# A graph layer and a two-of-eight expert layer in one kernel: scale chain without the biases, statistics and masks re-dealt, gathers ahead of additions, masks two tiles ahead

## The chip, the cores and the metric
One core of a Trainium2 chip. The metric is device time in microseconds of one launch. The engines are TensorE (PE, with PEld for its weight loads), VectorE (DVE), ScalarE (ACT), GpSimd (POOL) and SyncE (SP); DMAs are issued from SP's, ACT's and POOL's queues.

## The reference, cut to what matters
With N = 4096 rows, D = 256 columns, an integer adjacency matrix of 4096 x 4096 and E = 8 experts:

```
z    = layernorm(x)
mask = (adj > 0);  deg = rowsum(mask)
agg  = mask @ z / max(deg, 1)
out  = concat(z @ W_self + b_self, agg @ W_nb + b_nb) @ W_comb + b_comb
x    = x + relu(out)
t    = layernorm(x)
logits = t @ Wg + bg;  top 2 of 8, softmax over the two
x    = x + sum over the two of w_e * (gelu(t @ W1[e] + b1[e]) @ W2[e] + b2[e])
```

The adjacency matrix is 64 MB of int32 and is by far the largest thing that is read.

## The kernel before, in words
The rows are 32 tiles of 128. The kernel folds W_self and W_nb into W_comb, so that z needs one product with a folded weight of 256 x 512: its halves are the neighbour rows and the self rows. The neighbour rows are what the mask multiplies. Numbers are split into a high and a low half of 16 bits; PE multiplies both, so a "high half" and a "low half" of the same data are made one after the other, usually the high one by ScalarE and the low one by VectorE, which needs the high one. Scales of powers of two for the split come from the maxima of the data.

There is no scheduler. Each engine has its own list, written out in program order, and semaphores tie the lists together; an instruction that waits holds up everything behind it on its engine or queue. The stages, in order:

*The front.* SP and ACT issue loads of weights and x. VectorE makes statistics of four tiles at a time (`stats`); POOL takes the power (`rstd`), and ScalarE (first 8 tiles) or POOL (the others) normalise. PE folds the weights; VectorE takes maxima (`fold_max`, one for the gate's weights at line 841); PE spreads them by a product with ones (line 1202); VectorE makes the scales `scw` (lines 852 to 857); ScalarE and VectorE split the folded weights (`wf`). VectorE also spreads the two bias columns over 128 columns each (`bbig`, line 844), and PE multiplies them with W_comb into the constant row (line 1209). Before the maximum of the gate's weights, VectorE waits for three loads on one semaphore: the gate's weights and both bias columns.

*The row products.* 16 pairs of tiles (`PAIRS`, line 1229 on PE). For a pair PE needs its transposed high and low halves (made five pairs ahead, `AHEAD`), makes the neighbour rows and the self rows; ScalarE writes the neighbours' high half (`z_hi`, line 694) and the self rows (line 696), VectorE the low half (`z_lo`, line 876). PE's pair i waits for the low half and the self rows of pair i - 2. Between the pairs stand statistics of later tiles and the masks of the first tiles (`MASKS` gives the pair after which each is made; `HELD` = 4 are transposed at once).

*Loads and masks of the adjacency.* A tile is 128 rows of 16 KB, in two halves. SP loads the one (`load_adj`, 8 DMAs of 128 KB, line 439); POOL gathers the other (`gather`, 2 indirect DMAs, line 559). `stage` has two slots for each half. VectorE turns SP's half into a mask (`masks`, line 818), ScalarE the gathered half (line 667); the next load into a slot waits for the mask that read it (`s_mD`, `s_mA`). `mask` has two buffers, `maskT` four. VectorE transposes a tile's mask (line 825) when both halves are there and writes `maskT`, which PE reads (lines 1220, 1221). A mask waits for the transposition of the tile two before it.

*The tile loop.* Every engine runs `main_step(t)` for t = 0 to 31 and some more. PE: sums of the neighbours of tile t (64 products), then transposes the normalised rows of tile t - 2 (line 1264, which waits for VectorE's low half at line 909) and the gate's product. VectorE: the tile t - 3 is read from PE's bank (from line 899), normalised rows of tile t - 4 (lines 894, 909), statistics, the mask and the transposition of tile t, and then, in every fourth step each, the experts' maxima (`expert_max`), scales, low halves (`expert_lo`, line 967), the choice of experts (`choose`) and the slots. The low halves and the choice are in the same step (t = 5, 9, 13, ...). ScalarE: copies and casts of earlier tiles, the mask of tile t, and in the same every fourth step the high halves of an expert's weights (`expert_hi`, line 722). POOL: a power per tile, the gather of tile t + 2 and the dispatch of rows to experts.

*SP's list in the loop.* `load_adj(t)` for all t in order; behind tiles 3, 7, 11, ... stands `load_expert(k)`, two DMAs of 256 KB into one buffer, which wait until the low halves of expert k - 1 have been made (`s_el`).

*The experts.* Rows gathered by expert, two products each, results scattered, then added to x. The change touches nothing there.

Of the kernel before, what the change touches and what calls it, by code (L numbers as in the profile page):

```python
# [6 lines left out]
ALU = mybir.AluOpType  # L7
# [9 lines left out]
P = 128  # L17
# [6 lines left out]
def gnn_moe_kernel(nc, x, adj, W_self, b_self, W_nb, b_nb, W_comb, b_comb, Wg, bg, W1, b1, W2, b2, out):  # L24
# [7 lines left out]
    N, D = x.shape  # L32
    E, _, H = W1.shape
    NT = N // P
    B = 4
    NG = NT // B
# [35 lines left out]
    with ExitStack() as ctx:  # L72
# [3 lines left out]
        def sem(name):  # L76
            return ctx.enter_context(nc.semaphore(name))
# [186 lines left out]

        s_w, s_small, s_bc, s_b12 = sem("weights_loaded"), sem("small_loaded"), sem("rows_of_biases_loaded"), sem("expert_biases_loaded")
        s_x = [sem("x0_loaded"), sem("x1_loaded"), sem("x2_loaded"), sem("x4_loaded"), sem("x6_loaded")]
# [112 lines left out]

        MASKS, HELD = (0, 2, 5, 8, 11, 13), 4  # L380
        FIRST = len(MASKS)

# [38 lines left out]
        def _(sp):  # L421
            for w, m in enumerate((W_self, W_nb)):
                sp.dma_start(wraw[:, w], m.rearrange("(t p) n -> p t n", p=P)).then_inc(s_w, 16)
            for i in range(3):
                load_x(sp, i, (0, 1))
            sp.dma_start(wg_f[:, :, :], Wg.rearrange("(t p) n -> p t n", p=P)).then_inc(s_small, 16)
            for w, b_ in enumerate((b_self, b_nb)):
                sp.dma_start(bcol[:, w, :], b_.rearrange("(t p) -> p t", p=P), allow_slow_non_contiguous=True).then_inc(s_small, 16)
            for i in range(3, len(XCUT) - 1):
                load_x(sp, i, (0, 1))  # L430

# [91 lines left out]
        def _(pool):  # L523
# [68 lines left out]
            for k in range(NG):  # L592
                rstd(k)
                if k == 1:
                    gather(0)
                if k >= OWN // B:
                    pool.wait_ge(s_nb, k + 1)
                    for t in range(B * k, B * k + B):
                        normalise(t)
                if k in (3, 5, 6):  # L600
                    gather((3, 5, 6).index(k) + 1)
            pool.dma_start(b1c[:, :, :], b1.rearrange("e (t p) -> p e t", p=P), allow_slow_non_contiguous=True).then_inc(s_b12, 16)
            self_and_const(0)
            self_and_const(1)
            gather(4)
            self_and_const(2)
            self_and_const(3)
            gather(5)
            self_and_const(4)
            self_and_const(5)  # L610
            gather(6)
            self_and_const(6)
            gather(7)
            self_and_const(7)
# [3 lines left out]
            for s in range(GATE_STEPS + 1):  # L618
# [9 lines left out]
                if PL + 2 <= s < NT:  # L628
                    pool.wait_ge(s_lgp, s - PL - 1)
                if FIRST <= s < NT - 2:  # L630
                    gather(s + 2)
                for _ in range(1 if s < NT - 2 else 2):
                    if sent < B * ((s - SLOT + (s == LAST_POWERS - 1)) // B + 1):
                        dispatch(sent)
                        sent += 1
# [15 lines left out]
        def _(act):  # L651
# [51 lines left out]
            def main_step(t, u, known):  # L703
# [65 lines left out]
        def _(dve):  # L769
# [68 lines left out]
            stats(2)  # L838
            dve.wait_ge(s_small, 16 * 3)
            dve.wait_ge(s_idt, 4)  # L840
            v.tensor_reduce(fmx[:, 1:2], wg_f[:, :, :].rearrange("p t n -> p (t n)"), AX.X, ALU.max, apply_absolute_value=True).then_inc(s_fmx, 1)
            for w in range(2):
                for t in range(KT):
                    v.tensor_scalar(bbig[:, w, t, :], ones[:, :], bcol[:, w, t:t + 1], None, ALU.mult).then_inc(s_bb, 1)
# [11 lines left out]
            v.tensor_scalar(scw[:, 2:4], fp2[:, :], 2.0 ** -14 / XS, None, ALU.mult).then_inc(s_scw, 1)  # L856
            v.tensor_scalar(scw[:, 4:5], fin[:, 0:1], 2.0 ** 14 * XS * UNIT, None, ALU.mult).then_inc(s_scw, 1)
            dve.wait_ge(s_scw, 3)
            v.tensor_scalar(wg_s[:, 0], wg_f[:, :, :], scw[:, 1:2], None, ALU.mult).then_inc(s_wf, 1)
            dve.wait_ge(s_wf, 1)  # L860
            v.scalar_tensor_tensor(wg_s[:, 1], wg_f[:, :, :], scw[:, 1:2], wg_s[:, 0], ALU.mult, ALU.subtract).then_inc(s_wf, 1)
            for t in range(KT):
                dve.wait_ge(s_wfh, t + 1)
                v.scalar_tensor_tensor(wf[:, 1, t, :], fold[t][:, :], scw[:, 0:1], wf[:, 0, t, :], ALU.mult, ALU.subtract).then_inc(s_wf, 1)
            for i in range(2, AHEAD):
                zt_lo(i)
            def const_row():
                dve.wait_ge(s_bc, 32)
                dve.wait_ge(s_cp, 1)
                v.tensor_tensor(const_bc[:, :], cbank[:, 0:D], const_bc[:, :], ALU.add).then_inc(s_cb, 1)  # L870

            for i in range(PAIRS):
                if i in (0, 2, 4, 6):
                    stats(NG // 2 + i // 2)
                dve.wait_ge(s_uh, i + 1)
# [4 lines left out]
                if i in MASKS:  # L880
                    t = MASKS.index(i)
                    masks(t, t, t)
                    if t < HELD:
                        mask_transpose(t, t, t)
                if i == 1:
                    const_row()

            def main_step(t, u, known):
# [22 lines left out]
                if live(known, X1):  # L911
# [247 lines left out]
        def _(pe):  # L1159
# [47 lines left out]
            for w in range(2):  # L1207
                for kt in range(KT):
                    last = mm(cbank[:, 0:D], bbig[:, w, kt, :], wraw[:, 2 + w, kt, :],
                              start=(w + kt == 0), stop=(w + kt == KT))  # L1210
            last.then_inc(s_cp, 1)
            z_transpose(4)

# [64 lines left out]
            for i in range(PAIRS):  # L1278
# [97 lines left out]
```

## Time and profile before

| | |
|---|---|
| median of 3 runs | 518.41 us (515.45 to 519.13) |
| the profiled execution | 517.82 us, its span 516.0 us |
| mean granted TensorE clock | 0.927 |
| PE, PEld busy | 437.2, 382.3 us |
| DVE, ACT, POOL busy | 392.8, 242.4, 317.9 us |
| HBM read, written | 96.52, 26.93 MB |

Times in the rows are us from the start of the span. A row of the timeline has its start, its length, the engine, the line, the operation, what it writes and reads, and in square brackets how long the engine was idle before it and what ended that. SPq is SP's queue: its rows are the time of issuing, not of the transfer. A granted clock of 1.00 is 2.4 GHz, 0.50 is 1.2 GHz.

### The profile page before, as it was taken

The page shows a single profiled execution, that of the slowest core. Times are in us where ns is not written, and L with a number is a line of the kernel's source. Part 1 is how long each engine was busy: PE and PEld are TensorE (multiplying, and loading weights), DVE is VectorE, ACT ScalarE, POOL GpSimd, SP SyncE. Part 2 cuts the span into 40 slices and gives each one's busy share as a digit, 9 for nine tenths or more (in the row PEclk, how much of TensorE's full clock was granted, in tenths as well). Part 3 has the DMA queues.
Part 4 walks back from the last instruction along what each step waited for, and adds up shares of the span by engine and source line. Part 5 has one row for each costly group of instructions (what it writes and reads, how often), then busy time and mean ns, then how long its engine had stood idle before and what let it go on. Part 6 is the DMA issues. An engine that isn't in the chain of part 4 may idle for free.

```text
span 516.0 us, 12758 instructions
## 1 busy us (share of the span) xinstructions
PE 437.2 (85%) x4130; PEld 382.3 (74%) x4130; DVE 392.8 (76%) x1186; ACT 242.4 (47%) x371; POOL 317.9 (62%) x314
## 2 busy tenths in 40 slices
PE   4499397999999999999799896992899999997720
PEld 3389385888888888888688785782689999986610
DVE  3689365167789998997977978977778878779982
ACT  2356354303434444343434423323388888886630
POOL 2756399601435677775666757375777877774570
PEclk9879788999999999999899999796899999999975
DMA  8996829901899999999999999488675555598665
GB/s 265 229 262 200 239 52 269 252 2 48 249 294 273 302 338 283 313 290 312 308 290 295 297 298 292 146 245 266 234 225 179 181 174 171 172 329 345 198 214 163
DMA packets 49168, 122.47 MB, mean 237 GB/s; under 512 B 11081, under 2 KB 20173, under 8 KB 48080
## 3 DMA queue, kind: packets, MB, share of 16 engines
q1 hardware_dynamic: 31632, 68.29, 45.4%
q0 software_dynamic: 16080, 50.49, 31.8%
q10 hardware_dynamic: 1392, 2.88, 2.0%
q8 instruction: 35, 0.57, 0.5%
q14 instruction: 29, 0.24, 0.1%
HBM read 96.52 MB, written 26.93 MB: 239 GB/s over the span
## 4 chain that ended last, share of the span: by engine, by line
PE 27%; DVE 23%; DMA 17%; issue 15%; POOL 9%; ACT 4%; DVEq 3%; SPq 1%; POOLq 0%; ACTq 0%
DMA stage<-in_adj_dram,gidx 13%; PE bank L1220 11%; PE bank L1221 11%; DVE rows L1108 5%; ACT mask L667 3%; PE bank L1229 3%; DMA bcol<-in_L_gnn_b_nb_dram 3%; POOL stage L559 2%; DVE stage L1114 2%; DVEq L391 2%; POOL dispatched L570 2%; DVE gate L1122 1%; DVE x_sb L1138 1%; DMA maskT<-pair_out 1%; DVE maskT L825 1%
## 5 line engine op out<-in xcount | busy, mean ns | idle before, releaser
L1220 PE MATMUL bank<-z_flat,maskT 128*128 128x257 f16 x1024 | 231.0, 277 | 0.0
L1221 PE MATMUL bank<-z_lo,maskT 128*128 128x256 f16 x1024 | 230.8, 276 | 0.0
L642 POOL DMA_INDIRECT pair_out<-rows,enum x78 | 89.7, 1150 | 37.4 <-issue 20.3
L1220 PEld LDWEIGHTS bank<-z_flat,maskT 128*128 128x128 fp8e4 x1024 | 101.4, 99 | 13.3
L1221 PEld LDWEIGHTS bank<-z_lo,maskT 128*128 128x128 fp8e4 x1024 | 101.3, 99 | 12.6
L559 POOL DMA_INDIRECT stage<-in_adj_dram,gidx x64 | 67.0, 1048 | 49.4 <-PE bank L1229 27.3
L570 POOL DMA_INDIRECT dispatched<-rows,slot x64 | 69.6, 1088 | 26.7 <-issue 16.7
L667 ACT ACTIVATE mask<-stage,m 128x2048 fp8e4<-128x2048 int32 x32 | 64.1, 2003 | 42.7 <-DMA stage<-in_adj_dram,gidx 42.7
L1322 PE MATMUL bank<-stage,w 128*128 128x256 f16 x468 | 58.9, 277 | 5.6 <-DVE stage L1100 5.4
L626 POOL TENSOR_TENSOR rs<-ve,mhalf 128x1 f32<-128x1 f32 x32 | 35.0, 1093 | 43.5 <-DVE ve L919 43.0
L1342 PE MATMUL bank<-w,stage 128*128 x468 | 57.6, 273 | 2.7 <-DVE stage L1114 2.6
L1229 PE MATMUL bank<-wf,w 128*128 128x256 f16 x384 | 49.5, 292 | 12.0 <-DVE z_lo L876 11.8
L1229 PEld LDWEIGHTS bank<-wf,w 128*128 128x128 f16 x384 | 39.9, 105 | 19.7 <-issue 12.7
L1322 PEld LDWEIGHTS bank<-stage,w 128*128 x468 | 44.4, 99 | 12.0 <-issue 6.8
L1342 PEld LDWEIGHTS bank<-w,stage 128*128 128x128 f16 x468 | 44.7, 98 | 9.7 <-issue 3.7
L825 DVE STREAM_TRANSPOSE maskT<-mask 128x1024 uint32<-128x1024 uint32 x32 | 39.9, 1245 | 14.4 <-ACT mask L667 12.1
L709 ACT COPY xT<-bank 128x512 f16<-128x512 f16 x32 | 18.6, 581 | 68.6 <-PE bank L1229 58.7
L713 ACT CAST rows<-xh 128x256 f16<-128x256 f32 x32 | 13.0, 405 | 74.2 <-DVE xh L894 74.0
L818 DVE TENSOR_SCALAR mask<-stage 128x2048 fp8e4<-128x2048 int32 x32 | 43.6, 1364 | 5.1 <-DMA stage<-in_adj_dram 5.0
L747 ACT ACTIVATE stage<-bank,b1c,sc 128x256 f32<-128x256 f32 x78 | 41.8, 559 | 11.8 <-PE bank L1322 11.0
L736 ACT ACTIVATE rows<-rows,gate 128x256 f32<-128x256 f32 x78 | 35.4, 500 | 19.1 <-DVE rows L1108 18.9
L1100 DVE COPY stage<-bank 128x1024 f16<-128x1024 f16 x39 | 27.0, 691 | 21.2 <-PE bank L1322 18.2
(179 smaller groups left out, 597.0 us busy)
## 6 DMA issues: line engine op xcount, KB each, us to landing
stage<-in_adj_dram SPq DMA_DIRECT2D x256, 128.0 KB
stage<-dispatched SPq DMA_DIRECT2D x39, 260.0 KB
wst<-in_L_ffn_W_dram SPq DMA_DIRECT2D x16, 256.0 KB, 10.2
z_lo<-pair_out SPq DMA_DIRECT2D x4, 1024.0 KB, 6.3
dispatched<-pad SPq DMA_DIRECT2D x15, 260.0 KB, 5.2
out_dram<-x_sb SPq DMA_DIRECT2D x28, 128.0 KB
maskT<-pair_out SPq DMA_DIRECT2D x3, 1024.0 KB, 8.8
x_sb<-in_x_dram ACTq DMA_DIRECT2D x6, 256.0 KB, 10.2
```

The costliest lines, as they stand in the source:

```text
L559: gp.indirect_dma_start(out=stage[:, s, b - 2, :], out_offset=None, in_=adj_q[:, :], in_offset=bass.IndirectOffsetOnAxis(ap=gidx[:, 0:1], ...
L570: gp.indirect_dma_start(out=xs_dram[:, :], out_offset=bass.IndirectOffsetOnAxis(ap=slot[:, t, c:c + 1], axis=0), in_=rows_f[:, t, :], in_o ...
L642: gp.indirect_dma_start(out=yp_dram[:, :], out_offset=bass.IndirectOffsetOnAxis(ap=enum[:, a, s:s + 1], axis=0), in_=ysb[:, a, s, :], in_o ...
L667: sc.activation(mask[:, u % 2, 2:4, :], stage[:, s], ACT.Sigmoid, bias=m100[:, 0:1], scale=200.0, saturate=False).then_inc(s_mA, 1)
L747: sc.activation(ehid[:, u % 2, h, :], hps[2 * (u % 2) + h][:, 0:TT], ACT.Gelu, bias=b1c[:, bass.ds(ex, 1), h], scale=sc1[:, bass.ds(ex, 1) ...
L818: v.tensor_scalar(mask[:, u % 2, 0:2, :], stage[:, s], 0.0, None, ALU.is_gt, saturate=False).then_inc(s_mD, 1)
L825: v.transpose(maskT32[u % 4], mask32[u % 2]).then_inc(s_T, 1)
L1220: mm(acc[u % 2][:, 0:D + 1], a, z_hi[:, i, :], start=(i == 0), stop=False)
L1221: last = mm(acc[u % 2][:, 0:D], a, z_lo[:, i, :], start=False, stop=(i == NT - 1))
L1229: last = mm(out_, lhs(xp * KT + kt), w(wp, kt), start=(first and n == 0), stop=(final and n == 3 * KT - 1))
L1322: last = mm(hps[2 * r + h][:, 0:TT], w, exT[:, r, (xp * KT + kt) * TT:(xp * KT + kt + 1) * TT], start=(n == 0), stop=(n == 3 * KT - 1))
L1342: last = mm(fold[r][:, s * H:s * H + H], ehl[:, r, xp, kt, s * P:s * P + P], w, start=(n == 0), stop=(n == 3 * KT - 1))
```

## The change
Six edits:
- The gate weights' load goes behind the first block of x instead of behind the third; the bias columns' loads go last, on a semaphore of their own.
- VectorE takes all maxima of the folded weights without waiting for the biases; statistics of tiles 12 to 15 come after the split of the weights; the bias columns are spread in pair 1, the constant row is added in pair 4 and PE's product of the biases comes after pair 3.
- Statistics of the four last groups stand ahead of pairs 0, 1, 2 and 4 (before: 0, 2, 4, 6); masks behind pairs 3, 5, 7, 9, 11 and 13 (before: 0, 2, 5, 8, 11, 13), and each of the first four transpositions behind the pair of the next mask instead of its own.
- POOL's gathers of tiles 2 and 3 stand behind groups 6 and 7 (before: 5 and 6), those of tiles 4 to 7 ahead of one or two additions of self rows that stood ahead of them.
- In the loop VectorE and ScalarE make the mask of tile t + 2 in step t, on VectorE behind the transposition of tile t.
- POOL gathers tile t + 4 in step t, and dispatches two tiles a step from step 28 instead of 30.

```diff
-        MASKS, HELD = (0, 2, 5, 8, 11, 13), 4
-        FIRST = len(MASKS)
+        MASKS, HELD, MADE = (3, 5, 7, 9, 11, 13), 4, 2
+        STATS = {0: 4, 1: 5, 2: 6, 4: 7}
...
# SP
-            for i in range(3):
+            load_x(sp, 0, (0, 1))
+            sp.dma_start(wg_f[:, :, :], Wg.rearrange("(t p) n -> p t n", p=P)).then_inc(s_small, 16)
+            for i in range(1, len(XCUT) - 1):
                 load_x(sp, i, (0, 1))
-            sp.dma_start(wg_f[:, :, :], Wg.rearrange("(t p) n -> p t n", p=P)).then_inc(s_small, 16)
...
-                sp.dma_start(bcol[:, w, :], ...).then_inc(s_small, 16)
-            for i in range(3, len(XCUT) - 1):
-                load_x(sp, i, (0, 1))
+                sp.dma_start(bcol[:, w, :], ...).then_inc(s_bcol, 16)
...
# POOL
-                if k in (3, 5, 6):
-                    gather((3, 5, 6).index(k) + 1)
+                if k in (3, 6, 7):
+                    gather((3, 6, 7).index(k) + 1)
...
             self_and_const(0)
+            gather(4)
             self_and_const(1)
-            gather(4)
             self_and_const(2)
+            gather(5)
             self_and_const(3)
-            gather(5)
+            gather(6)
             self_and_const(4)
             self_and_const(5)
-            gather(6)
+            gather(7)
             self_and_const(6)
-            gather(7)
             self_and_const(7)
...
-                if FIRST <= s < NT - 2:
-                    gather(s + 2)
-                for _ in range(1 if s < NT - 2 else 2):
+                if HELD <= s < NT - 2 - MADE:
+                    gather(s + 2 + MADE)
+                for _ in range(1 if s < NT - 2 - MADE else 2):
...
# ScalarE, main_step
-                if live(known, 0) and known >= FIRST:
-                    masks(t, u, known)
+                if HELD <= known < NT - MADE:
+                    masks(t + MADE, u + MADE, known + MADE)
...
# VectorE, front
-            dve.wait_ge(s_small, 16 * 3)
-            dve.wait_ge(s_idt, 4)
+            fold_max(0)
+            dve.wait_ge(s_small, 16)
             v.tensor_reduce(fmx[:, 1:2], wg_f...)
-            for w in range(2):
-                for t in range(KT):
-                    v.tensor_scalar(bbig[:, w, t, :], ...)
-            fold_max(0)
-            stats(3)
             fold_max(1)
             zt_lo(0)
-            zt_lo(1)
...
+            zt_lo(1)
             dve.wait_ge(s_scw, 3)
...
             for i in range(2, AHEAD):
                 zt_lo(i)
+            stats(3)
...
# VectorE, pairs
-                if i in (0, 2, 4, 6):
-                    stats(NG // 2 + i // 2)
+                if i in STATS:
+                    stats(STATS[i])
...
                 if i in MASKS:
                     t = MASKS.index(i)
+                    if 0 < t <= HELD:
+                        mask_transpose(t - 1, t - 1, t - 1)
                     masks(t, t, t)
-                    if t < HELD:
-                        mask_transpose(t, t, t)
                 if i == 1:
+                    biases()
+                if i == 4:
                     const_row()
...
# VectorE, main_step
-                if FIRST <= known < NT:
-                    masks(t, u, known)
                 if HELD <= known < NT:
                     mask_transpose(t, u, known)
+                if HELD <= known < NT - MADE:
+                    masks(t + MADE, u + MADE, known + MADE)
...
# PE
-            z_transpose(0)
-            z_transpose(1)
+            for i in range(3):
+                z_transpose(i)
             pe.wait_ge(s_fmx, 3)
...
-            z_transpose(2)
-            z_transpose(3)
-            pe.wait_ge(s_bb, 2 * KT)
-            pe.wait_ge(s_scw, 1)
-            for w in range(2): ...
-            z_transpose(4)
+            for i in range(3, AHEAD):
+                z_transpose(i)
...
+                if i == 3:
+                    const_product()
```

## Rows read from the trace of the kernel before

**Rows 1.** Busy us (and instructions) of each engine by stage.

```profile
core 0: us, PE busy (x) PEld busy (x) DVE busy (x) ACT busy (x) POOL busy (x), PEclk, DMA share, GB/s
...
30.60:95.30 64.70, 52.70 (x431) 44.85 (x429) 40.52 (x78) 35.50 (x49) 47.36 (x43) 0.86 0.73 204
95.30:147.00 51.70, 51.70 (x503) 46.30 (x501) 33.28 (x96) 12.17 (x18) 13.54 (x13) 1.00 0.48 141
147.00:203.00 56.00, 56.00 (x565) 50.25 (x563) 51.57 (x172) 23.46 (x27) 36.87 (x35) 1.00 1.01 299
203.00:350.00 147.00, 134.95 (x1308) 118.00 (x1305) 124.29 (x440) 54.41 (x61) 97.18 (x90) 0.95 0.97 282
```

**Rows 2.** PE's waits over the span: total us, times, longest.

```profile
PE bank L1264 <- DVE rows L909: 15.5, 8, 4.7
PE bank L1229 <- DVE z_lo L876: 11.8, 2, 8.2
```

**Rows 3.** Timeline of the front: start, us, engine, line, operation.

```profile
18.99 0.17 DVE L841 TENSOR_REDUCE fmx<-wg_f 128x1 bf16<-128x16 f32 x1 [3.13 <-DMA bcol<-in_L_gnn_b_nb_dram]
...
22.87 0.69 DVE L834 TENSOR_REDUCE fmx<-bank 128x1 bf16<-128x512 f32 x1
23.62 0.19 PE L1202 MATMUL bank<-fmx,ones 128*128 128x3 bf16 x1 [7.10 <-DVE fmx L834]
...
26.24 3.75 PE L1209 MATMUL bank<-w 128*128 128x256 f32 x8 [0.58 <-DVE scw L857]
...
30.63 3.15 PE L1229 MATMUL bank<-wf,w 128*128 128x256 f16 x24
```

**Rows 4.** Timeline of the row products: POOL, gathers, ScalarE's masks 2 and 4.

```profile
41.89 1.01 POOL L549 TENSOR_TENSOR rs<-ve,mhalf 128x4 f32<-128x4 f32 x1 [3.01 <-DVE ve L784]
...
47.99 0.94 POOL L559 DMA_INDIRECT stage<-in_adj_dram,gidx  x1 [0.30 <-issue]
...
57.77 2.00 ACT L667 ACTIVATE mask<-stage,m 128x2048 fp8e4<-128x2048 int32 x1 [7.50 <-DMA stage<-in_adj_dram,gidx]
...
75.09 0.95 POOL L559 DMA_INDIRECT stage<-in_adj_dram,gidx  x1 [0.30 <-issue]
...
84.11 2.00 ACT L667 ACTIVATE mask<-stage,m 128x2048 fp8e4<-128x2048 int32 x1 [4.78 <-DMA stage<-in_adj_dram,gidx]
...
95.28 0.27 PE L1220 MATMUL bank<-z_flat,maskT 128*128 128x257 f16 x1
```

**Rows 5.** Timeline of VectorE, reading of PE's sums in steps 9, 10, 14, 29.

```profile
146.06 0.22 DVE L899 TENSOR_SCALAR sdeg<-bank,scw 128x1 f32<-128x1 f32 x1 [0.50 <-PE bank L1221]
...
156.39 0.21 DVE L899 TENSOR_SCALAR sdeg<-bank,scw 128x1 f32<-128x1 f32 x1
...
187.08 0.21 DVE L899 TENSOR_SCALAR sdeg<-bank,scw 128x1 f32<-128x1 f32 x1
...
309.33 0.20 DVE L899 TENSOR_SCALAR sdeg<-bank,scw 128x1 f32<-128x1 f32 x1
```

**Rows 6.** Timeline of ScalarE and VectorE, steps 21 and 22.

```profile
245.86 1.32 ACT L722 ACTIVATE w<-wst,s 128x512 f16<-128x512 f32 x2
...
246.04 1.25 DVE L825 STREAM_TRANSPOSE maskT<-mask 128x1024 uint32<-128x1024 uint32 x1 [0.37 <-ACT mask L667]
247.21 1.41 DVE L967 SCALAR_TENSOR_TENSOR w<-wst,s,w 128x512 f16<-128x512 f32 x2
...
254.79 1.23 DVE L818 TENSOR_SCALAR mask<-stage 128x2048 fp8e4<-128x2048 int32 x1
```

**Rows 7.** SP's issues, VectorE's mask of tile 20, landing of experts' weights (L445).

```profile
149.98 4.05 SPq L439 DMA_DIRECT2D stage<-in_adj_dram  x8
154.08 0.94 SPq L445 DMA_DIRECT2D wst<-in_L_ffn_W_dram  x2
...
222.46 27.70 SPq L439 DMA_DIRECT2D stage<-in_adj_dram  x32
...
237.28 1.23 DVE L818 TENSOR_SCALAR mask<-stage 128x2048 fp8e4<-128x2048 int32 x1 [1.93 <-DMA stage<-in_adj_dram]
...
DMA to landing us min/median/max: 2.8/10.2/13.3
```

More of the change, by code:

```diff
@@ L262, in gnn_moe_kernel @@
         maskT8 = [maskT[:, i].rearrange("p (k m e) -> p k m e", k=NG, e=B) for i in range(4)]
-        s_w, s_small, s_bc, s_b12 = sem("weights_loaded"), sem("small_loaded"), sem("rows_of_biases_loaded"), sem("expert_biases_loaded")
+        s_w, s_small, s_bcol, s_bc, s_b12 = sem("weights_loaded"), sem("small_loaded"), sem("bias_columns_loaded"), sem("rows_of_biases_loaded"), sem("expert_biases_loaded")
         s_x = [sem("x0_loaded"), sem("x1_loaded"), sem("x2_loaded"), sem("x4_loaded"), sem("x6_loaded")]
@@ L423, in _ @@
                 sp.dma_start(wraw[:, w], m.rearrange("(t p) n -> p t n", p=P)).then_inc(s_w, 16)
-            for i in range(3):
+            load_x(sp, 0, (0, 1))
+            sp.dma_start(wg_f[:, :, :], Wg.rearrange("(t p) n -> p t n", p=P)).then_inc(s_small, 16)
+            for i in range(1, len(XCUT) - 1):
                 load_x(sp, i, (0, 1))
-            sp.dma_start(wg_f[:, :, :], Wg.rearrange("(t p) n -> p t n", p=P)).then_inc(s_small, 16)
             for w, b_ in enumerate((b_self, b_nb)):
-                sp.dma_start(bcol[:, w, :], b_.rearrange("(t p) -> p t", p=P), allow_slow_non_contiguous=True).then_inc(s_small, 16)
-            for i in range(3, len(XCUT) - 1):
-                load_x(sp, i, (0, 1))
+                sp.dma_start(bcol[:, w, :], b_.rearrange("(t p) -> p t", p=P), allow_slow_non_contiguous=True).then_inc(s_bcol, 16)
             def load_adj(t):
@@ L838, in _ @@
             stats(2)
-            dve.wait_ge(s_small, 16 * 3)
-            dve.wait_ge(s_idt, 4)
+            fold_max(0)
+            dve.wait_ge(s_small, 16)
             v.tensor_reduce(fmx[:, 1:2], wg_f[:, :, :].rearrange("p t n -> p (t n)"), AX.X, ALU.max, apply_absolute_value=True).then_inc(s_fmx, 1)
-            for w in range(2):
-                for t in range(KT):
-                    v.tensor_scalar(bbig[:, w, t, :], ones[:, :], bcol[:, w, t:t + 1], None, ALU.mult).then_inc(s_bb, 1)
-            fold_max(0)
-            stats(3)
             fold_max(1)
             zt_lo(0)
-            zt_lo(1)
             dve.wait_ge(s_fmr, 1)
@@ L864, in _, with biases @@
                 v.scalar_tensor_tensor(wf[:, 1, t, :], fold[t][:, :], scw[:, 0:1], wf[:, 0, t, :], ALU.mult, ALU.subtract).then_inc(s_wf, 1)
+            dve.wait_ge(s_idt, 4)
             for i in range(2, AHEAD):
                 zt_lo(i)
+            stats(3)
+            def biases():
+                dve.wait_ge(s_bcol, 32)
+                for w in range(2):
+                    for t in range(KT):
+                        v.tensor_scalar(bbig[:, w, t, :], ones[:, :], bcol[:, w, t:t + 1], None, ALU.mult).then_inc(s_bb, 1)
             def const_row():
@@ L1202, in _, with const_product @@
             mm(fms, ones[:, :], fmx[:, 0:3], start=True, stop=True).then_inc(s_fmr, 1)
-            z_transpose(2)
-            z_transpose(3)
-            pe.wait_ge(s_bb, 2 * KT)
-            pe.wait_ge(s_scw, 1)
[L1207 to L1211, printed above, removed]
-            z_transpose(4)
+            for i in range(3, AHEAD):
+                z_transpose(i)
+            def const_product():
+                pe.wait_ge(s_bb, 2 * KT)
+                for w in range(2):
+                    for kt in range(KT):
+                        last = mm(cbank[:, 0:D], bbig[:, w, kt, :], wraw[:, 2 + w, kt, :],
+                                  start=(w + kt == 0), stop=(w + kt == KT))
+                last.then_inc(s_cp, 1)
             def neighbours(u, half, first):
```

## The prediction
> **What bounds the kernel now.** I read the table of stages first, then PE's waits, then the timeline of each stage. The stages [rows 1] differ in their limit. From 30.6 to 95.3 us (the row products) PE is busy 52.7 of 64.7 us and its granted clock falls to 0.86; the DMA engines are busy 0.73 of the time. From 95.3 to 147 PE is never idle while the DMA share is 0.48. From 147 on the DMA share is 1.01 at 299 GB/s, and from 203 to 350 PE loses 12 us. PE's two large waits [rows 2] say on whom: 11.8 us in the row products on the low halves of the neighbour rows, and 15.5 us in the tile loop on the low halves of the normalised rows, which VectorE writes at the start of its step. So in the loop PE is held by VectorE's step, and I look at what holds that.
>
> **The front: scales of the folded weights.** VectorE is free at 15.86 (18.99 less its wait of 3.13) and stands there for the bias columns; the product of the maxima runs at 23.62 and the first row product at 30.63 [rows 3]. Without the bias wait the queue is two maxima of 0.69, the gate's maximum of 0.17 and one low half of 0.7, so the product of the maxima can run at 15.86 + 2.25 = 18.1, 5.5 us earlier. The gate weights now go ahead of most of x. What their small packets delay x by, the trace does not show apart: between nothing and 1 us (three such small loads stand behind the whole wait of 3.13); I take nothing, since they need to land only by 16. The bias product of 3.75 us [rows 3] leaves the place ahead of the first row product and stands behind the fourth pair: no work saved, but 2 us more of the start. First row product at about 23.2, 7.4 earlier. This reaches the end only as far as the loads of the next stage let it.
>
> **The row products.** Pairs take 3.15 us each [rows 3], so PE alone would be done at 23.2 + 16 x 3.15 + 3.75 = 77.4. What ends last is a chain of masks and gathers: a gather into a stage half needs ScalarE's mask of two tiles before. Now the gather of tile 2 is issued up to 48.9 and its mask waits 7.5 us, to 57.77; the gather of tile 4 has its second half issued at 75.09, behind two additions and a mask that comes late in the list, lands for the mask at 84.11, and the tile loop starts 11.2 us after that mask starts, at 95.28 [rows 4].
> After the change the gather of tile 2 stands behind group 6's rows instead of group 5's. Statistics come pair by pair, so GpSimd works the groups back to back; a group with the gather behind it takes 41.89 to 48.93, 7.0 us [rows 4]. Four groups of 4.6 and the gather of tile 1 (2.4), from statistics of group 3 at about 27.5 (weights split at 23, three low halves, four tiles of statistics), put it at 48, with shorter groups at 44; I take 46.5, where it is now. Mask 2 then ends at 59.8 as now. It no longer blocks pair 6 but pair 8, and VectorE's transposition stands one mask later, so it waits for nothing. The gather of tile 4 follows at 60, its second half at 62, lands 9.0 later as now (75.09 to 84.11), at 71, and with the same 11.2 us the loop starts at 82.3: **13 us earlier**. Bounds: 77.4 (PE alone, 18 earlier), and, if one wait of 7.5 comes back, 90 (6 earlier). The additions behind the gathers are GpSimd work that nobody reads before the loop's third step: nothing. The four bias copies and the constant row on VectorE lie under PE's pairs: nothing; without that cover they cost some 1.5 us.
>
> **The tile loop.** Here each queue has to be read. VectorE's step pattern repeats every four tiles and takes 187.08 - 156.39 = 30.7 us with no wait in it; five such groups are 153.5, but steps 9 to 29 take 309.33 - 146.06 = 163.3 [rows 5]. The other 9.8 are waits for loads and for ScalarE's masks. Two steps ahead, the transposition finds its mask ready; that wait goes. Two new ones come.
> First, ScalarE's mask of tile t+2 overwrites the buffer of tile t, so it starts behind VectorE's transposition, and the expert's high halves stand behind it on ScalarE. In every fourth step VectorE goes from the transposition straight to the low halves, which need them: now they start at once (246.04 + 1.25, then 247.21) [rows 6]. After: mask 2.00 [rows 4] plus 1.32 for the high halves, less VectorE's own mask of 1.23 [rows 6], so 2.1 us in each group.
> Second, SP's queue. It is one list: loads of tile 4k+3, then the next expert's weights, which wait for the last expert's low halves (step 4k+1), then tile 4k+4. Now the loads of tile 4k+4 are released by a mask in step 4k+2, behind that wait. With masks two ahead they would be released in step 4k, but the weights' wait holds them to the end of the low halves in step 4k+1; and they are needed in step 4k+2 instead of 4k+4. What remains is 248.62 to 254.79, plus the transposition now ahead of the mask, 6.2 + 1.25 = 7.4 us [rows 6]. What is needed: issuing the weights (0.94) and eight loads (4.05) and the smallest landing time seen, 2.8, make 7.8 [rows 7], a stall of 0.4 at least. At most: such a half landed 14.8 us after its release (222.46 to 237.28), which with the weights is a stall of 8.3 [rows 7]. Between them: weights 0.52 MB, half a tile 1.05 and the neighbour's gather 1.05 at 299 GB/s [rows 1] take 8.8, with 2.8 for landing 11.6, a stall of 4.2. I take that: the transfers do share the engines, but after a pause in SP's queue no backlog stands before them. VectorE stands in its mask then, and behind it the next step's low halves, which PE waits for [rows 2].
> A group becomes 30.7 + 2.1 + 4.2 = 37.0; five are 185.0 against 163.3, 21.7 more. Steps 30 and 31 have no mask (2 x 1.23 less). **The loop becomes 19 us longer**; by the bounds, from 2 shorter to 40 longer. The pause also empties the DMA engines for part of each group, so the bandwidth limit is no longer what ends the steps.
> The loads as such do not get faster by being asked for earlier: the DMA share is at 1.01 already [rows 1]. The Trainium skill, page "DMA: Bandwidth & Descriptors", section "Issuing engines are not separate DMA queues", says the same of the engines: whoever issues, transfers run on the same sixteen. By that rule alone the loop would gain nothing and lose nothing, 505 us; the trace agrees as to the share.
> After the loop (350 us on) nothing is changed but dispatches going out in twos two steps earlier: nothing.
>
> **Sum.** The profiled execution took 517.8 us (span 516.0). 517.8 - 13 + 19 = 524. The median of the runs stands 0.6 above it; I leave that in the rounding. Under 1% cannot be told from no change here, so faster means below 513.2 and slower above 523.6.
>
> **The rivals.**
> *The loads are in time* (faster side). If the eight loads land in 7.8 us, the group is 30.7 + 2.1 + 0.4 = 33.2, five are 166, less 2.5: the loop is as long as now and the front's 13 us stay: 505. For it: in the pause the engines have little to do. Against it: gathers and dispatches share them, and the tiles that waited on SP now (as at 237.28 [rows 7]) are exactly those behind an expert's weights. It decides where the stall is below 2.0 us per group (5 x (32.8 + 2.0) is 174, 11 more than now, less 2.5 and 13). Chance 0.2.
> *Everything waited for comes back.* Both new waits hide and VectorE's 9.8 us of waiting and with them most of PE's 15.5 us [rows 2] go: 517.8 - 13 - 11 = 494. Against it: the order of SP's list is fixed in the code. The Trainium skill, same page, section "Rules for kernel authors", advises to issue a transfer early and wait late; by it this case would be the result. Here the early issue is stopped in the queue, so chance 0.08.
> *The loads are later still*, as under today's full load: stall 6.5, group 39.3, five 196.5, loop 31 longer: 536. Chance 0.12.
> *The front gives only 6 us*, because the gather of tile 2 slips behind group 6 or a mask waits again, with the loop as forecast: 531. Chance 0.1.
>
> **How the numbers follow.** The forecast, front earlier and loop longer by more, has 0.5; with 3 us of doubt in the front and 1.4 us per group in the stall it reaches from 514 to 533, somewhat more of it above 523.6 than below. Faster: the first two rivals, less their upper edge, 0.25. Same: the lower part of the forecast, 0.23. Slower: its upper part and the last two rivals, 0.52. A range from 502 to 538 leaves out the second rival and the edges of the others. The time is 524.
>
> **What would show it.** The product of the maxima near 18 and the first row product near 23; the first product of the tile loop near 82 (wrong front if above 88). In the loop, VectorE's low halves of the expert idle about 2 us on ScalarE in each group; VectorE's masks of tiles 8, 12, 16 and so on wait on SP's loads, where now only late ones do; SP's queue shows the weights' wait in every group; DMA share below 1 from 147 on; group period near 37. If the group stays at 33 or less, the stall was mis-sized and the kernel is faster; if the loop starts at 82 and ends less than 255 us later, the forecast is wrong.

## The result and the profile after

The changed kernel takes **540.8 us** (median of 10 runs, 538.65 to 545.37) against 518.77 (512.9 to 521.4) for the kernel before: a ratio of 1.0466, interval 1.0413 to 1.0519. The forecast was 524 with a range of 502 to 538: the direction was right, the size too small. The single trace of each kernel is one execution: that of the changed kernel has a span of 539.3 us, 23.3 more than that of the kernel before.

Stages first, at the windows of [rows 1] (us busy, number of instructions, granted clock, DMA share, GB/s):

```profile
core 0: us, PE busy (x) PEld busy (x) DVE busy (x) ACT busy (x) POOL busy (x), PEclk, DMA share, GB/s
...
30.60:95.30 64.70, 60.53 (x530) 53.42 (x529) 46.83 (x85) 34.95 (x48) 53.50 (x52) 0.97 0.81 224
95.30:147.00 51.70, 47.99 (x459) 41.95 (x457) 35.04 (x93) 17.47 (x18) 13.39 (x16) 0.97 0.69 193
147.00:203.00 56.00, 48.22 (x445) 40.76 (x443) 40.21 (x142) 18.12 (x22) 27.39 (x27) 0.91 0.92 257
203.00:350.00 147.00, 121.59 (x1137) 103.42 (x1135) 111.39 (x380) 48.67 (x54) 79.58 (x78) 0.93 0.84 240
```

The window of the row products is better used: PE is busy 60.5 us where it had 52.7, and the loop now starts inside it. From 147 us on every engine does less in the same time, and the DMA share there is 0.92 and 0.84 instead of 1.01 and 0.97: the transfers no longer fill their engines. The waits say what took their place (total us, times, longest):

```profile
ACT mask L667 <- DVE maskT L825: 83.0, 24, 6.4
...
DVE mask L818 <- DMA stage<-in_adj_dram: 40.9, 10, 8.9
PE bank L1270 <- DVE rows L915: 38.5, 12, 6.0
...
DVE w L973 <- ACT w L722: 14.1, 7, 2.2
...
PE bank L1235 <- DVE z_lo L880: 2.1, 1, 2.1
```

and of SP's queue alone (L445 is the weights' wait):

```profile
SPq L445 <- DVE w L973: 110.8, 7, 24.9
SPq L439 <- DVE mask L818: 81.6, 18, 22.4
```

The same two waits in the kernel before, of SP's queue at the weights and of VectorE's masks:

```profile
SPq L445 <- DVE w L967: 27.5, 1, 27.5
...
DVE mask L818 <- DMA stage<-in_adj_dram: 5.0, 4, 1.9
```

These read from the bottom up. SP's list stands 110.8 us at the experts' weights, seven times, where it stood once. VectorE's masks wait 40.9 us for the tiles behind them (5.0 before). VectorE's low halves wait for ScalarE 7 times 2.0 (no such wait before). PE, which depends on VectorE's next step, waits 38.5 where [rows 2] have 15.5. The largest line, ScalarE's masks behind the transposition (83.0), is a second candidate; experiment 3 tests it.

**Where the 23.3 us lie.** VectorE's reading of PE's sums in steps 9, 29 and 34, as in [rows 5]:

```profile
141.50 0.21 DVE L905 TENSOR_SCALAR sdeg<-bank,scw 128x1 f32<-128x1 f32 x1
...
331.06 0.21 DVE L905 TENSOR_SCALAR sdeg<-bank,scw 128x1 f32<-128x1 f32 x1
...
371.11 0.21 DVE L905 TENSOR_SCALAR sdeg<-bank,scw 128x1 f32<-128x1 f32 x1
```

| stretch | before | after | difference | forecast |
|---|---|---|---|---|
| start to the first product of the loop | 95.28 | 81.64 | -13.6 | -13 |
| from there to step 9 | 50.8 | 59.9 | +9.1 | 0 |
| steps 9 to 29, five groups | 163.3 | 189.6 | +26.3 | +21.7 |
| steps 29 to 34 | 40.9 | 40.1 | -0.8 | -2.5 |
| step 34 to the end | 165.8 | 168.2 | +2.4 | 0 |

(Step 34 is VectorE's last reading, 350.2 us before.) In the last stretch only dispatches moved; in experiments 1, 9 and 10 below it takes 167.6, 166.8 and 166.0, so it varies by more than 1 us between traces, and no run isolates the 2.4.

**One hold in full**, step 5 into step 6, the worst of them. Timeline of VectorE and SP's queue:

```profile
110.11 1.41 DVE L973 SCALAR_TENSOR_TENSOR w<-wst,s,w 128x512 f16<-128x512 f32 x2 [1.98 <-ACT w L722]
111.55 0.90 SPq L445 DMA_DIRECT2D wst<-in_L_ffn_W_dram  x2
...
112.49 24.11 SPq L439 DMA_DIRECT2D stage<-in_adj_dram  x32
...
124.52 1.23 DVE L818 TENSOR_SCALAR mask<-stage 128x2048 fp8e4<-128x2048 int32 x1 [8.92 <-DMA stage<-in_adj_dram]
```

The low halves start 1.98 us late because ScalarE made a mask first. At their end SP is let go: weights at 111.55, the loads of tile 8 from 112.49 (the first eight of the thirty-two). VectorE wants that tile at 115.6 and has it at 124.5, 13.0 us after the low halves ended.

**The front.** VectorE's third block of statistics, the product of the maxima, the first row product, and the first product of the loop:

```profile
16.61 1.40 DVE L775 BATCH_NORM_STATS2 st<-x_sb 128x6 f32<-128x256 f32 x4 [0.82 <-DMA x_sb<-in_x_dram]
...
20.10 0.18 PE L1208 MATMUL bank<-fmx,ones 128*128 128x3 bf16 x1 [1.08 <-DVE fmx L834]
...
24.81 5.00 PE L1235 MATMUL bank<-wf,w 128*128 128x256 f16 x24 [0.94 <-DVE wf L859]
...
81.64 0.27 PE L1226 MATMUL bank<-z_flat,maskT 128*128 128x257 f16 x1
```

The first row product is 5.8 us earlier than at [rows 3], not 7.4, and the loop starts 13.6 earlier all the same. The start of the loop differs between executions, though: in experiment 2, whose lists are those of the kernel before up to there, it is 90.74 and not 95.28, and in the ten traces with this new front (this one and experiments 1, 3 to 9 and 11) it lies between 80.46 and 82.99. The times are the safer measure of the front (experiment 1).

### The profile page after: what moved, and what is told of

It reads as the page before. It is cut to its first block, busy times and chain, and to the rows that moved or that the text cites. A ratio compares the mean times of both kernels' runs of the same rounds, so it can differ in the third digit from the quotient of the medians.

```text
span 539.3 us, 12757 instructions
## 1 busy us (share of the span) xinstructions
PE 446.6 (83%) x4130; PEld 383.9 (71%) x4130; DVE 395.2 (73%) x1186; ACT 242.5 (45%) x371; POOL 302.8 (56%) x314
## 4 chain that ended last, share of the span: by engine, by line
DVE 31%; PE 26%; DMA 16%; issue 11%; SPq 6%; POOL 4%; ACT 4%; DVEq 1%; POOLq 0%; ACTq 0%
DMA stage<-in_adj_dram 9%; PE bank L1330 7%; PE bank L1350 7%; SPq L439 5%; DVE maskT L825 4%; PE bank L1226 3%; PE bank L1227 3%; DMA stage<-in_adj_dram,gidx 3%; DVE mask L818 3%; PE bank L1317 3%; PE bank L1235 2%; DMA x_sb<-in_x_dram 2%; DVE w L973 2%; POOL rows L583 2%; DVE xh L910 2%
## 5 line engine op out<-in xcount | busy, mean ns | idle before, releaser
L1226 PE MATMUL bank<-z_flat,maskT 128*128 128x257 f16 x1024 | 238.1, 282 | 0.0
L1227 PE MATMUL bank<-z_lo,maskT 128*128 128x256 f16 x1024 | 237.7, 281 | 0.0
L559 POOL DMA_INDIRECT stage<-in_adj_dram,gidx x64 | 69.2, 1082 | 81.2 <-ACT mask L667 61.3
L1226 PEld LDWEIGHTS bank<-z_flat,maskT 128*128 128x128 fp8e4 x1024 | 103.2, 101 | 15.0
L1227 PEld LDWEIGHTS bank<-z_lo,maskT 128*128 128x128 fp8e4 x1024 | 103.0, 101 | 14.3
L818 DVE TENSOR_SCALAR mask<-stage 128x2048 fp8e4<-128x2048 int32 x32 | 46.9, 1465 | 44.5 <-DMA stage<-in_adj_dram 40.9
L1350 PE MATMUL bank<-w,stage 128*128 x468 | 60.1, 280 | 2.7 <-DVE stage L1120 2.7
L1235 PE MATMUL bank<-wf,w 128*128 128x256 f16 x384 | 47.9, 287 | 5.1 <-DVE z_lo L880 2.1
L626 POOL TENSOR_TENSOR rs<-ve,mhalf 128x1 f32<-128x1 f32 x32 | 20.0, 625 | 55.3 <-DVE ve L925 55.1
L747 ACT ACTIVATE stage<-bank,b1c,sc 128x256 f32<-128x256 f32 x78 | 42.1, 560 | 15.4 <-PE bank L1330 13.1
L1235 PEld LDWEIGHTS bank<-wf,w 128*128 128x128 f16 x384 | 39.2, 103 | 12.3 <-issue 4.6
L1270 PE MATMUL bank<-ident,rows 128*128 128x128 f16 x128 | 13.2, 229 | 38.6 <-DVE rows L915 38.5
```

The lines of the kernel that those rows point to most:

```text
L559: gp.indirect_dma_start(out=stage[:, s, b - 2, :], out_offset=None, in_=adj_q[:, :], in_offset=bass.IndirectOffsetOnAxis(ap=gidx[:, 0:1], ...
L747: sc.activation(ehid[:, u % 2, h, :], hps[2 * (u % 2) + h][:, 0:TT], ACT.Gelu, bias=b1c[:, bass.ds(ex, 1), h], scale=sc1[:, bass.ds(ex, 1) ...
L818: v.tensor_scalar(mask[:, u % 2, 0:2, :], stage[:, s], 0.0, None, ALU.is_gt, saturate=False).then_inc(s_mD, 1)
L1226: mm(acc[u % 2][:, 0:D + 1], a, z_hi[:, i, :], start=(i == 0), stop=False)
L1227: last = mm(acc[u % 2][:, 0:D], a, z_lo[:, i, :], start=False, stop=(i == NT - 1))
L1235: last = mm(out_, lhs(xp * KT + kt), w(wp, kt), start=(first and n == 0), stop=(final and n == 3 * KT - 1))
```

## The experiments

Each ran beside the kernel before, which took 518.8 us in the session of experiments 1 to 4, 515.4 in that of 5 to 8 and 516.2 in that of 9 to 11; so across sessions the ratios are to be compared, not the times. "Loop of before" means masks, gathers and transpositions in the loop as they were. The last two columns are of one trace each.

| | edit | us (median) | ratio and interval | step 9 | steps 9 to 29 |
|---|---|---|---|---|---|
| change | | 540.8 | 1.047 [1.041, 1.052] | 141.5 | 189.6 |
| 1 | new front, loop of before | 505.7 | 0.977 [0.968, 0.986] | 132.8 | 163.7 |
| 2 | front of before, new loop | 549.2 | 1.064 [1.053, 1.074] | 150.2 | 189.4 |
| 3 | weights two tiles later in SP's list | 511.7 | 0.988 [0.979, 0.996] | 132.6 | 169.8 |
| 4 | high halves ahead of the mask | 528.8 | 1.024 [1.015, 1.033] | 136.7 | 180.1 |
| 5 | 3 and 4 | 506.2 | 0.984 [0.976, 0.992] | 132.9 | 165.0 |
| 6 | masks one step ahead, not two | 507.2 | 0.986 [0.976, 0.995] | 133.8 | 165.1 |
| 7 | 1, with a hold of that kind in each group of SP's list | 544.3 | 1.054 [1.046, 1.063] | 133.4 | 198.1 |
| 8 | 6 and 3 and 4 | 550.0 | 1.065 [1.054, 1.076] | 137.5 | 206.3 |
| 9 | one load of weights moved | 531.8 | 1.032 [1.029, 1.035] | 131.8 | 188.2 |
| 10 | 1, gate's weights behind x | 503.2 | 0.977 [0.973, 0.981] | 130.5 | 163.6 |
| 11 | 6 and 4 | 509.0 | 0.985 [0.982, 0.988] | 132.3 | 169.4 |

**1 and 2. The two halves of the change alone.**

```diff
# 1: the loop of before
-        MASKS, HELD, MADE = (3, 5, 7, 9, 11, 13), 4, 2
+        MASKS, HELD = (3, 5, 7, 9, 11, 13), 4
+        FIRST = len(MASKS)
...
-                if HELD <= known < NT - MADE:
-                    masks(t + MADE, u + MADE, known + MADE)
+                if FIRST <= known < NT:
+                    masks(t, u, known)
# 2: the kernel before with its loop edited the other way round
```

> The changed front and row products with the loop of before (masks and gathers as before). Theory Q (the loss is made in the loop, by SP's list and by ScalarE's order): the loop starts near 82 and takes its 163 us from step 9 to 29 as before, so 505 to 507 us. Rival B (the loop is limited by transfers, so what the front gains is waited away in the loop): 515 to 519 us, with PE's wait for VectorE's low halves grown from 15.5 to some 28 us.

> The front and row products of before with the changed loop (masks two tiles ahead). Theory Q: the loop's loss of some 36 us does not depend on the front, so 552 to 556 us, and tile 8's mask waits some 9 us on SP's loads. If the loss comes partly of the earlier start (loads of the front still under way when the loop begins), 540 to 546 us.

The first came out as expected, 505.7: the front brings 13.1 us at the end, 7 to 17 by the interval. From 147 to 203 us that kernel is at the limit of its transfers, as the kernel before was:

```profile
147.00:203.00 56.00, 56.00 (x572) 50.28 (x570) 48.92 (x153) 23.67 (x26) 38.76 (x36) 1.00 1.01 295
```

The second, 549.2, is 3 to 7 below its expectation, but the loss is all there, with steps 9 to 29 at 189.4 as in the change, 59.5 us from the loop's first product to step 9, and tile 8's mask waiting 8.7. In its trace the loop starts 4.5 us earlier than in that of the kernel before, about what is missing. The loop's edit costs 30 us by itself.

**3, 4 and 5. The two holds, one at a time and together.**

```diff
# 3, SP's list
-                if t % B == 3:
-                    load_expert((t - 3) // B)
+                if t % B == 1 and t > 1:
+                    load_expert((t - 5) // B)
+            load_expert(E - 1)
# 4, ScalarE's step
-                if HELD <= known < NT - MADE:
-                    masks(t + MADE, u + MADE, known + MADE)
                 if u % B == ESPLIT % B and live(known, ESPLIT):
                     expert_hi(div(t, u, known, ESPLIT, B))
+                if HELD <= known < NT - MADE:
+                    masks(t + MADE, u + MADE, known + MADE)
```

> The changed kernel, with one edit: in SP's list the expert's weights stand behind tile 4k+5 instead of 4k+3. Theory Q: SP no longer stands 110.8 us in front of tiles 8, 12, 16, ...; VectorE's masks wait below 8 us on SP's loads instead of 40.9, the 14.1 us behind ScalarE's high halves stay; 508 to 515 us. Rival M (masks tied to the transposition make ScalarE, and so the gathers, late): 535 to 541 us.

> The changed kernel, with one edit: ScalarE makes the expert's high halves ahead of the mask of tile t+2, not behind it. Theory Q: VectorE's 14.1 us (7 times 2.0) behind the high halves go to nothing, and the weights' wait in SP's list ends 2 us earlier each time, so 10 to 14 us less: 527 to 531 us. If these waits are covered by the loads' lateness: 538 to 541 us.

> The changed kernel with both edits: the weights behind tile 4k+5 in SP's list and ScalarE's high halves ahead of its mask. Theory Q: the two waits were all the loop lost, so VectorE waits below 8 us for SP's loads and for nothing behind the high halves; 497 to 503 us, at or a little below the changed front with the old loop (505.7). If two tiles ahead are worth the 9.8 us of waiting of the old loop: 493 to 497 us.

SP's list is worth 29 us, ScalarE's order 12. Rival M of experiment 3 asked for 535 to 541 and fell at 511.7, though ScalarE's masks still wait 50.7 us for the transposition there. The waits of experiment 3 on VectorE:

```profile
DVE w L974 <- ACT w L723: 15.4, 7, 3.2
...
DVE mask L819 <- DMA stage<-in_adj_dram: 7.8, 5, 2.7
```

The masks' 40.9 us have become 7.8 and the low halves' wait stays: two separate holds. In experiment 4 it is the reverse (masks 39.0, no such wait for ScalarE). Together they bring 34.6 us, or 32 by the ratios, less than the sum of 41. From 147 to 203 the transfers are at their limit again:

```profile
147.00:203.00 56.00, 55.22 (x563) 49.39 (x561) 48.54 (x153) 22.23 (x25) 32.10 (x34) 1.00 1.04 298
```

So experiment 5 missed its 497 to 503: with both holds gone, masks two ahead give 506.2 and masks of before 505.7, their ratios' intervals overlapping. Asking earlier bought nothing that can be seen. That the transfers are the reason is shown for this window alone: from 203 to 350 us the share is 0.87 in experiment 5 and 0.95 in experiment 1, and what ends the steps there no run isolates.

**6. Masks one step ahead.**

```diff
-        MASKS, HELD, MADE = (3, 5, 7, 9, 11, 13), 4, 2
+        MASKS, HELD, MADE = (3, 5, 7, 9, 11), 4, 1
...
-            gather(7)
```

> The changed kernel with masks one tile ahead instead of two (five masks in the row products, gathers of tile t+3 in step t); SP's list and ScalarE's order as in the change. Theory Q: tile 4k+4 is then released in step 4k+1, the step in which the weights' wait ends, so the list holds it for 3 us and it is needed in step 4k+3; and the mask's buffer is free, so ScalarE waits for no transposition. Both waits go without touching either order: 498 to 505 us. Rival M (any mask ahead of its tile hurts): above 520 us.

507.2, a little above its 498 to 505. SP's list and ScalarE's order are those of the change, and the loss is gone: with one step ahead a tile is needed a step later, so the hold has time to pass (VectorE's masks wait 6.7 us in all). With this list, it is the second step of lead that costs. (VectorE's low halves still wait 9.3 us for ScalarE.)

**7. The hold without the lead.** The kernel of experiment 1, with the weights ahead of tile 4k+2.

```diff
             for t in range(NT):
+                if t % B == 2 and t > 2:
+                    load_expert((t - 2) // B)
                 load_adj(t)
-                if t % B == 3:
-                    load_expert((t - 3) // B)
+                if t == 3:
+                    load_expert(0)
```

> The changed front with the loop of before, masks not ahead, and one added hold: in SP's list the expert's weights stand ahead of tile 4k+2 instead of behind 4k+3, so that tile's loads wait for the low halves of step 4k+1 and are needed in step 4k+2. Theory Q: the hold alone makes the loss: 6 us of VectorE's waiting per group for SP's loads, some 40 us in all, loop 20 to 30 longer, 525 to 537 us against 505.7. Rival M: 505 to 510 us.

544.3, more than the 525 to 537 expected, but the mechanism is bare here: no mask is made ahead, and the same wait appears.

```profile
DVE mask L821 <- DMA stage<-in_adj_dram: 57.9, 14, 9.1
```

It comes 14 times, not 7: two tiles of a group are late (in the third group by 7.03 and 2.57 us). I had priced one.

**8 and 11. Both repairs with one step ahead: a miss, and its cause.**

```diff
# 8: experiment 6 with the edits of 3 and 4;  11: experiment 6 with the edit of 4 alone
```

> Masks one tile ahead with both edits (weights behind tile 4k+5, high halves first). Theory Q: nothing is left for the edits to remove except ScalarE's high halves behind a late gather, so within 4 us of one ahead alone: 497 to 504 us.

> Masks one step ahead and the expert's high halves ahead of ScalarE's mask, with SP's list as in the changed kernel (weights behind tile 4k+3). With one step ahead and the weights moved behind tile 4k+5 as well the time was 550, against a forecast of 497 to 504; the trace of that run put it on the weights, which then went out only in step 4k+2 and were awaited by the maxima for 63 us. Theory (SP's order was the cause there, ScalarE's order costs nothing and saves the 9 us that VectorE's low halves wait): no large wait for the weights, 500 to 507, at or just below the 507.2 of one step ahead alone, since the transfers are near their limit. Rival (ScalarE's order was what cost in that run: masks behind the high halves come too late when there is only one step of lead): VectorE and the gathers wait for ScalarE's masks by 20 us or more, 520 to 550.

Experiment 8 was to be the best kernel and took 550.0. Its waits:

```profile
DVE emx L954 <- DMA wst<-in_L_ffn_W_dram: 63.1, 6, 13.0
...
PE bank L1258 <- DVE emx L955: 48.6, 6, 11.1
```

The same list holds on its other side. One step ahead, tile 4k+5 is released only in step 4k+2; the weights now stand behind its loads, and the maxima ask for them in step 4k+3. Experiment 11 leaves the list and moves only ScalarE's mask: 509.0, where the rival wanted 520 to 550. So the list was the cause and not ScalarE's order. That it is a little above its 500 to 507 I leave open; the low halves no longer wait, but VectorE's masks wait 21.1 us.

**9. The steps ahead of step 9.**

```diff
-                if t % B == 3:
+                if t % B == 3 and t != 7:
                     load_expert((t - 3) // B)
+                if t == 9:
+                    load_expert(1)
```

> The changed kernel with one of seven loads of expert weights moved: expert 1's stands behind tile 9 in SP's list instead of tile 7, so the loads of tile 8 no longer stand behind a wait for expert 0's low halves. The steps ahead of step 9, which the prediction did not price, took 9.1 us more than in the kernel before, and VectorE's mask of tile 8 waited 8.9 us in them. Theory (tile 8's hold is that loss): step 9 near 132.5 instead of 141.5, the later groups as long as in the changed kernel, 531 to 534 us. Rival (those steps are longer for another reason: the additions left behind by the front, or ScalarE's order): step 9 at 138 or later, 538 to 542. Second rival (the time won is lost again because the transfers of the next group come no earlier): step 9 at 132.5 and yet 538 to 542.

```profile
131.75 0.22 DVE L907 TENSOR_SCALAR sdeg<-bank,scw 128x1 f32<-128x1 f32 x1
```

Step 9 comes 9.75 us earlier than in the change; 1.0 of that is an earlier start of the loop in this trace (80.66), so the hold itself is 8.8 of the 9.1 us that the forecast had at nothing (51.1 us from the loop's first product to step 9, where the change has 59.9 and the kernel before 50.8). The time is 531.8, 9.0 less (7.5 by the ratios), with the other groups about as long as in the change (188.2 against 189.6).

**10. The gate's weights behind x.** On the kernel of experiment 1.

```diff
-            sp.dma_start(wg_f[:, :, :], ...).then_inc(s_small, 16)
-            for i in range(1, len(XCUT) - 1):
+            for i in range(1, 3):
+                load_x(sp, i, (0, 1))
+            sp.dma_start(wg_f[:, :, :], ...).then_inc(s_small, 16)
+            for i in range(3, len(XCUT) - 1):
                 load_x(sp, i, (0, 1))
```

> The new row products with the old tile loop, and one load moved: the gate weights go out behind the x of the first four tiles on SP's list, not ahead of it. In the changed kernel VectorE waited 2.95 us for the second block of x and its third block of statistics began at 16.61, where the kernel before had it at 13.70; the product of the maxima ran at 20.1 and not at 18.1 as forecast. Theory (the gate's small packets hold x up): third block of statistics near 13.7, product of the maxima at 18 to 19 (the gate's maximum may now wait up to 1 us), first row product 1 to 2 us earlier than 24.8, and at most 2 us off the time: 503 to 506. Rival (x is held up by ScalarE's ten loads or by the weights): third block of statistics still at 16 or later, no change, 504 to 507. In the second case the maxima also are no earlier.

```profile
13.36 1.41 DVE L778 BATCH_NORM_STATS2 st<-x_sb 128x6 f32<-128x256 f32 x4 [0.77 <-DMA x_sb<-in_x_dram]
...
17.51 0.17 DVE L844 TENSOR_REDUCE fmx<-wg_f 128x1 bf16<-128x16 f32 x1 [1.39 <-DMA wg_f<-in_L_ffn_Wg_dram]
...
18.34 0.18 PE L1211 MATMUL bank<-fmx,ones 128*128 128x3 bf16 x1 [1.77 <-DVE fmx L837]
...
23.11 4.85 PE L1238 MATMUL bank<-wf,w 128*128 128x256 f16 x24 [0.45 <-DVE wf L862]
```

The third block of statistics is 3.25 us earlier than in the change, the product of the maxima 1.8, the first row product 1.7 and the loop's first product 1.9 (79.75). Executions differ, but in the ten traces with the gate's load ahead of x the third block begins at 16.30 to 17.63, the maxima at 19.79 to 21.12 and the first row product at 24.46 to 25.81: all later than here. The gate's load did hold x up. The trace keeps the lead over that of experiment 1 (2.3 us at the loop's first product, 2.4 at step 34, 335.07 against 337.51); the ratio, 0.977 for both, is too coarse to show 2 us.

## Why the prediction was wrong in size

**The front: right in size, 13.6 for 13, but partly by luck.** The product of the maxima came at 20.1, not 18.1: "I take nothing" for the gate's load was the failed term, worth 1.8 by experiment 10, in which the maxima (18.34) and the first row product (23.11) are where the forecast had them. The chain of gathers came out at the forecast's times: tile 4's second half issued at 62.05 (62), its mask on ScalarE at 72.38 (71). That is in part luck: mask 2 ended at 56.0 and not at 59.8, but tile 4's gather then stood behind an addition of POOL until 59.75. And the chain no longer set the start of the loop; PE did. Before, PE waited for a low half that comes behind ScalarE's mask 4 (84.11 in [rows 4]) and ran on into the loop; after, its last four pairs start ahead of that mask and run on into the loop:

```profile
87.42 8.02 PE L1229 MATMUL bank<-wf,w 128*128 128x256 f16 x48 [3.58 <-DVE z_lo L876]
...
69.49 12.31 PE L1235 MATMUL bank<-wf,w 128*128 128x256 f16 x96 [2.11 <-DVE z_lo L880]
```

So the 11.2 us that the forecast carried over were PE's work behind that mask, which after the change no longer stands behind it, and 82.3 for 81.64 is luck too. PE alone was to be done at 77.4; 1.6 later at the start and 2.1 lost twice behind slow masks make 83.2, less 1.9 for a shorter bias product 81.3 (both in the last section). The first pair took 5.3 us from its start to the next, not 3.15, and the later ones 3.06 or less, which about cancels.

**ScalarE's mask ahead of the high halves: right.** 2.1 us per group forecast, 14.1 / 7 = 2.0 measured; experiment 4 takes it away and shortens the five groups by 9.5, 1.9 each. Taking off VectorE's own mask of 1.23 was right: it now runs while ScalarE makes its mask.

**SP's list: right mechanism, undersized.** The stall was put at 4.2 us per group, as 11.6 needed less 7.4 left. In the five groups of steps 9 to 29 the tile landed 11.0, 12.3, 12.8, 13.7 and 12.3 us after the low halves, 12.4 on average, and VectorE stood 3.71, 4.99, 5.52, 6.37 and 4.57 us, 5.0 on average. A group is thus 30.7 + 2.0 + 5.0 = 37.7, measured 37.9, forecast 37.0. What the 0.8 more are, no run isolates. One thing the sum left out: behind the weights SP issues the loads of two tiles without a pause (sixteen in 8.11 us from 151.04), where the forecast counted one half tile. The forecast's lower bound for the loop is also slightly off: a stall of 0.4 makes it 0.2 longer, not 2 shorter.

**The step that failed: a sum over steps 9 to 29 was taken for the loop.** The forecast multiplied by five groups and said nothing of what lies ahead of them. There is one more hold there, that of tile 8, and it is the dearest: 8.9 us, because step 5 has no choice of experts on VectorE yet. That work (3.3 us in step 9, 149.99 to 153.25) is part of the 7.4 us left in later groups, so only 4.1 were left here (111.5 to 115.6), and 13.0 were needed. Experiment 9 removes it alone: 8.8 us of that stretch. The traces differ by 23.3 us where the forecast's terms make 6.2. Of the 17.1 missed, the stretch ahead of step 9 is 9.1 and the groups are 4.6 (26.3 for 21.7); 1.7 are what steps 29 to 34 did not give back, 2.4 lie in the tail, and the front gave 0.6 more. The last three no run isolates.

**The rivals.** "The loads are in time" asked for a stall below 2.0 and fell with the first hold. "Everything comes back" (494) is what experiment 5 would have shown if the holds were all: it gave 506. "The loads are later still" (stall 6.5, 536) is nearest in time, but at a stall of 5.0 it is not what happened, and "the front gives only 6 us" fell with 81.64. The forecast's other argument fits better: [rows 1] showed a DMA share of 1.01, and experiments 1, 5 and 6, with masks none, two and one ahead, end within 2 us of each other, at shares of 1.01 to 1.04 and 295 to 300 GB/s from 147 to 203 us (0.87 to 0.95 from 203 to 350). The Trainium skill, page "DMA: Bandwidth & Descriptors", section "Issuing engines are not separate DMA queues", says that all issuers share sixteen engines; no run here moves a load to another issuer. The Trainium skill, same page, section "Rules for kernel authors", advises to issue early and wait late. Here this did nothing that can be seen where it worked (experiment 5), and cost 35 us in the change (against experiment 1), 29 of which go when the load that waits ahead of it in SP's list is moved (experiment 3).

## What to carry to other kernels

Before a load is asked for earlier, read the list that issues it: whatever wait stands ahead of it there now has to end earlier too, and a transfer moved past one wait can land behind another (experiment 8). Price such a hold for its first occurrence and not only for the repeating group; the pipeline's first turn has less other work to hide it. And where the DMA share is already at 1, do not count on an earlier request: here it was worth nothing that could be seen (experiments 1, 5 and 6), and the part of the change that shortens the front is the one to keep (experiments 1 and 10, 0.977).

## What the runs showed that I had not expected

VectorE's mask, 1.23 us at [rows 6], took 4.91 and 4.47 us in the new row products where it ran beside POOL's additions of self rows (`self_and_const`). The first of the two, and one of the kernel before, where two masks took 2.93 and 3.24:

```profile
55.94 4.91 DVE L818 TENSOR_SCALAR mask<-stage 128x2048 fp8e4<-128x2048 int32 x1
57.36 2.39 POOL L589 TENSOR_TENSOR rows<-rows,const_bc 128x1024 f32<-128x1024 f32 x1
...
68.09 4.69 POOL L589 TENSOR_TENSOR rows<-rows,const_bc 128x1024 f32<-128x1024 f32 x2
70.94 2.93 DVE L818 TENSOR_SCALAR mask<-stage 128x2048 fp8e4<-128x2048 int32 x1
```

The mask ends 1.10 us after the addition has ended in the one (60.85 and 59.75) and 1.09 in the other (73.87 and 72.78). In all 13 traces every mask that overlaps such an addition ends 1.08 to 1.18 us after it, however early it began. The addition thus seems to hold the mask up; no run takes the addition away. Behind each of the two slow masks PE stood 2.1 us, before 61.55 and before 69.49.

The product of the bias columns is eight matmuls of the same shape in both kernels: 3.75 us at [rows 3], where the granted clock is 0.50 (the 1.2 GHz level), and 1.89 after, where it is 1.00. The first pair of row products has the reverse: 5.00 us after, at a granted clock of 0.54, against 3.15 before at 0.88. In these two traces the move of the bias product thus saved PE next to nothing: 3.75 us before, against 1.89 for the product and 1.85 more for the first pair (4.33 to 5.30 us in the ten traces with this front).
